# Rotary sine product in a second buffer, and the attention-output copy placed behind the exponentials

## The edit

The sine product goes to R2 and R2B in turn. The wait of VectorE for GpSimd's add moves from ahead of the sine product to ahead of the product with the inverse norms, which reads the add's result. In ScalarE's step the copy of the attention output moves from ahead of the four exponentials to behind them; the exponentials now follow the squares.

```diff
+        R2B = sb("R2B", [P, CB, 256])
...
-            COSk, SINk, R1k = (COSL, COSL1), (SINL, SINL1), (R1, R1B)
+            COSk, SINk, R1k, R2k = (COSL, COSL1), (SINL, SINL1), (R1, R1B), (R2, R2B)
...
                         if there(g + 3) and not feed_forward_at(g - 1):
                             squares(g + 3)
-                        if there(g - 2):
-                            l, b, pair, c = where(g - 2)
-                            act.wait_ge(o_ps.sem, o_ps.take())
-                            nc.scalar.activation(
-                                OTS[:, pair, c * CB * P:(c + 1) * CB * P]
-                                .rearrange("p (j t q) -> p t j q", j=CB, t=2),
-                                PO[:, :, 0:P].rearrange("p t (j q) -> p t j q", j=CB), ACT.Copy)\
-                                .then_inc(o_free.sem, 1)
                         if there(g):
                             act.wait_ge(nmx_in.sem, nmx_in.take())
...
                             ex.then_inc(sc_free.sem, 1)
+                        if there(g - 2):
+                            l, b, pair, c = where(g - 2)
+                            act.wait_ge(o_ps.sem, o_ps.take())
+                            nc.scalar.activation(
+                                OTS[:, pair, c * CB * P:(c + 1) * CB * P]
+                                .rearrange("p (j t q) -> p t j q", j=CB, t=2),
+                                PO[:, :, 0:P].rearrange("p t (j q) -> p t j q", j=CB), ACT.Copy)\
+                                .then_inc(o_free.sem, 1)
...
-                        if there(g + 1):
-                            dve.wait_ge(rr_in.sem, rr_in.take())
                         if there(g + 2):
                             nc.vector.tensor_tensor(
-                                R2s[:, :, :, :, :].rearrange("p j g v d -> p (j g) v d"),
+                                R2s[g % 2].rearrange("p j g v d -> p (j g) v d"),
...
                         if there(g + 1):
+                            dve.wait_ge(rr_in.sem, rr_in.take())
                             nc.vector.scalar_tensor_tensor(QKg[(g + 1) % 2], RN[:, (g + 1) % 2, :].unsqueeze(2)
...
-                            nc.gpsimd.tensor_tensor(RR[:, :, :], R1k[(g + 1) % 2][:, :, :], R2[:, :, :],
+                            nc.gpsimd.tensor_tensor(RR[:, :, :], R1k[(g + 1) % 2][:, :, :], R2k[(g + 1) % 2][:, :, :],
```

More of the change, by code:

```diff
@@ L404, in mixed_layers_kernel @@
             VX = XB[:, :, 0:256].rearrange("p c (j n) -> p c j n", j=CB)
-            COSk, SINk, R1k = (COSL, COSL1), (SINL, SINL1), (R1, R1B)
+            COSk, SINk, R1k, R2k = (COSL, COSL1), (SINL, SINL1), (R1, R1B), (R2, R2B)
             SINs = [t[:, :, :].rearrange("p t (g v d) -> p t g v d", v=2, d=DH // 2) for t in SINk]
-            R2s = R2[:, :, :].rearrange("p j (g v d) -> p j g v d", v=2, d=DH // 2)
+            R2s = [t[:, :, :].rearrange("p j (g v d) -> p j g v d", v=2, d=DH // 2) for t in R2k]
             RRg = RR[:, :, :].rearrange("p j (g d) -> p (j g) d", d=DH)
```

## The computation

```python
def attn_layer(x, Wqkv, qs, ksc, Wo):          # 16 heads of 64, window 32
    qkv = x @ Wqkv
    q, k, v = (sh(t) for t in jnp.split(qkv, 3, -1))
    q = l2norm(q) * qs
    k = l2norm(k) * ksc
    q = q * cos * scale + rotate_half(q) * sin * scale
    k = k * cos * inv + rotate_half(k) * sin * inv
    out = local_attention(q, k, v)             # banded softmax(8 q k^T) v, 64 keys for each window of 32
    return out.transpose(0, 2, 1, 3).reshape(b, n, INNER) @ Wo

for i in range(DEPTH):
    x = attn_layer(shift_tokens(x), ...) + x
    x = ffn_layer(shift_tokens(x), ...) + x
```

## The kernel as it stood

| what | value |
|---|---|
| time, median of 3 runs | 2404.41 us (2404.14 to 2408.71) |
| profiled execution: its own time, its span | 2399.0 us, 2397.2 us |
| PE, DVE, ACT, POOL busy | 1998.2, 1799.2, 1509.4, 1241.7 us (83%, 75%, 63%, 52% of the span) |
| an undisturbed step, L591 to L591 | 1001.65 to 1005.26 us: 3.61 us |
| its exponentials, first start to the next QKT copy | 1002.06 to 1003.25 us: 1.19 us |
| start of QKT to start of XB, in it and in the first step behind a feed-forward part | 0.67 us (1003.25, 1003.92) and 0.48 us (1066.20, 1066.68) |
| feed-forward part: first L608 to the next L591 behind it | 1034.13 to 1070.27 us: 36.14 us |
| a step with a `shift_out`, L591 to L591 | 1073.88 to 1078.08 us: 4.20 us |
| a period of 32 steps with its feed-forward part, first L894 to first L894 | 912.19 to 1061.52 us: 149.33 us |

### Its profile

One profiled execution on the slowest core, in us unless ns is written; L12 is line 12 of the kernel. 1 busy time (PEld: TensorE's weight loads), 2 busy tenths in 40 slices (PEclk: granted clock), 3 DMA queues, 4 the chain that ended last, 5 costly groups with the idle time before them and its releaser, 6 DMA issues. The chain is left out here.

```text
span 2397.2 us, 81172 instructions
## 1 busy us (share of the span) xinstructions
PE 1998.2 (83%) x33532; PEld 1487.1 (62%) x33532; DVE 1799.2 (75%) x3984; ACT 1509.4 (63%) x5193; POOL 1241.7 (52%) x869
## 2 busy tenths in 40 slices
PE   5549999999999999999999999999999964763377
PEld 2337767577685776857767577675776732432255
DVE  4669879688796987969879698796977836685754
ACT  2238768587785877858778587785877823451122
POOL 1138757477573775837757377673765701221000
PEclk8679999999999999999999999999999986885699
DMA  2011111111111111111111111111110100001000
GB/s 96 0 36 39 33 31 47 43 44 33 31 51 42 43 31 33 49 42 43 31 33 52 38 44 30 33 53 38 39 31 27 38 3 12 1 0 54 0 0 17
DMA packets 86557, 80.34 MB, mean 34 GB/s; under 512 B 15040, under 2 KB 82624, under 8 KB 85568
## 3 DMA queue, kind: packets, MB, share of 16 engines
q1 hardware_dynamic: 86208, 75.37, 10.9%
HBM read 25.51 MB, written 1.05 MB: 11 GB/s over the span
## 5 line engine op out<-in xcount | busy, mean ns | idle before, releaser
L1009 POOL TENSOR_TENSOR RN<-N,minus_half 128x8 f32<-128x8 f32 x384 | 632.5, 1647 | 181.7 <-DVE N L936 181.7
L834 ACT ACTIVATE PB<-PS,NMX 128x64 f32<-128x64 f32 x1536 | 458.8, 317 | 1.0 <-DVE NMX L958 0.3
L591 PE MATMUL PS<-WQ,XS 128*128 128x256 f32 x1536 | 434.6, 406 | 15.3 <-SPq L539 12.7
L834 ACT ACTIVATION_READ_ACCUMULATOR PB<-PS,NMX 128x1 f32 x1536 | 325.5, 212 | 0.0
L1004 POOL TENSOR_TENSOR RR<-R1B,R 128x512 f32<-128x512 f32 x192 | 244.7, 1275 | 147.7 <-DVE QK L967 147.7
L1004 POOL TENSOR_TENSOR RR<-R 128x512 f32<-128x512 f32 x192 | 244.7, 1274 | 137.2 <-DVE QK L967 137.2
L736 PE MATMUL PS<-XB,VS 64*64 64x32 f32 x6144 | 212.4, 223 | 107.4 <-ACT XB L817 99.1
L591 PEld LDWEIGHTS PS<-WQ,XS 128*128 128x128 f32 x1536 | 261.3, 190 | 52.1 <-SPq L539 13.0
L736 PEld LDWEIGHTS PS<-XB,VS 64*64 64x64 f32 x6144 | 180.3, 133 | 158.8 <-issue 148.8
L967 DVE SCALAR_TENSOR_TENSOR QK<-RN,RR 128x512 f32<-128x512 f32 x384 | 261.7, 682 | 0.0
L824 ACT ACTIVATE BIG<-PS 128x256 f32<-128x256 f32 x384 | 147.2, 383 | 180.1 <-PE PS L736 180.1
(11 more groups left out here) (213 smaller groups left out, 3641.6 us busy)
## 6 DMA issues: line engine op xcount, KB each, us to landing
VS<-XB SPq DMA_DIRECT2D x384, 96.0 KB, 2.1
VS<-XB SPq DMA_DIRECT2D x288, 32.0 KB, 2.0
WQ<-in_wqkv SPq DMA_DIRECT2D x40, 192.0 KB, 2.4
WO<-in_wo SPq DMA_DIRECT2D x6, 512.0 KB, 3.8
BIG<-in_wgu SPq DMA_DIRECT2D x1, 2048.0 KB, 8.8
W<-in_w SPq DMA_DIRECT2D x6, 341.0 KB, 4.1
WQ<-in_wqkv SPq DMA_DIRECT2D x1, 1536.0 KB, 12.0
QKS<-in_qks SPq DMA_DIRECT2D x6, 256.0 KB, 3.4
```

The source lines that it names most:

```text
L591: mm = nc.tensor.matmul(PQ[:, m % 2, j * 256:(j + 1) * 256], XSb[b][:, t0:t0 + P], WQ[:, pair * 384:pair * 384 + 256], start=True, stop=True)
L834: ex = nc.scalar.activation(PB[:, g % 2, u, :], SC[:, h, DH * t:DH * t + DH], ACT.Exp, bias=NMX[:, u:u + 1], accum_out=PSUMS[:, g % 2, u:u ...
L1009: nc.gpsimd.tensor_tensor(RN[:, g % 2, :], N2[:, g % 2, :], minus_half[:, :], ALU.pow)
```

## A guess before measuring

TensorE was taken to set the pace, 3.61 us per undisturbed step. Saving 0.8 us in each of 10 periods and losing 0.1 in each of the last layer's 2 gave 8 us less: 2396.5 us, range 2390 to 2405.

## On the chip

About level: a run takes 0.34% less time than it did.

| kernel | median, runs | ratio to before, 95% interval |
|---|---|---|
| before | 2404.89 us (8) | |
| after | 2396.73 us (8) | 0.9966, 0.9957 to 0.9976 |

The change makes the kernel 0.34% faster, 8.2 us. The profiled execution after took 2397.5 us (span 2395.7), that of before 2399.0 (2397.2).

A forecast was written before the change was run, and what follows sets the result against it.

The forecast's parts named there:

- TensorE sets the pace of an ordinary step: Undisturbed step: ScalarE can be free at about 6.5, before the QKT copy at 6.86; step stays at 3.61 us.
- The gain lies in the steps with a shifted-output copy: Steps where a 0.63 us copy makes ScalarE late, 4.20 instead of 3.61 us: saves 0.8 us in each of 10 periods.
- the slack of 0.18 us: ScalarE's copy to XB, undisturbed step: starts 0.48 us after the QKT copy where nothing holds it, so 0.18 us to spare.
- 0.18 us for each of the two copies: The two shifted-output copies of a period: about 0.18 us of delay left for each, with exponentials 0.6 us earlier.
- 0.10 us for the first step behind the feed-forward part: The output copy there is no longer hidden in a wait: 0.10 us more, about 0.1 lost in each last-layer period.
- the second buffer and the moved wait: VectorE's wait for GpSimd's add does not bind, as the add ends well before its reader; R2B worth about nothing.
- The strongest way to the other side: Maxima come later too: 0.28 us of copy less 0.18 of slack on some 370 steps, 2440 us; slower given 0.06.

## Afterwards

### Why the prediction was right

Forecast were 2396.5 us; 2396.7 were measured. The main cause of the gain: moving the output copy behind the exponentials moved ScalarE's wait for TensorE from the middle of its step to the end, where the 20 shifted-output copies of the program can use it. In the two steps of a period that hold such a copy, the time beyond 3.61 us fell from 0.59 and 0.72 us to 0.21 or 0.31 and 0.32 us, 7.2 us over ten periods. Some 1.6 us net come from the two ends of the pipeline, which the forecast left out; that it met the median within 0.2 us is luck.

**TensorE sets the pace of an ordinary step: right.** The forecast was that ScalarE's freed time would buy nothing there, since the copy to XB starts right behind TensorE's value projection. The step is 3.61 us before and after, with the same 0.28 us of TensorE idle ahead of the product with the values. The exponentials did start earlier against TensorE: 0.41 us behind the projection of queries and keys before (1005.67 and 1005.26), 0.30 us ahead of it after (1005.78 and 1006.08), 0.7 us in all, where 0.6 were forecast. ScalarE spent it on the output copy, which now stands behind the exponentials, and on its 0.33 us wait for the transposes; VectorE, too, now waits 0.40 us for the scores. ScalarE's busy time even rose, from 1509.4 to 1524.5 us.

**The gain lies in the steps with a shifted-output copy: right, and shown by taking the copies away.** Without them the kernel before takes 2392.0 us, 14.3 us less, the steps that held them take 3.61 us, and the change is left with 3.0 of its 8.2 us, of which 1.6 lie at the ends of the pipeline. The size can be followed through the step. The QKT copy starts 1.60 us behind the projection of queries and keys in an ordinary step. In the two steps with a shifted-output copy it started 0.77 and 0.90 us later than that before, since ScalarE had spent its slack in the middle of the step, waiting for TensorE ahead of the output copy; after, it starts 0.49 and 0.50 us later. Of each delay 0.17 or 0.18 us are made up further on, because the copy to XB then follows 0.50 or 0.49 us behind the QKT copy and not 0.67: this is the slack of 0.18 us that the forecast had read. What is left is 0.59 and 0.72 us before, 0.31 and 0.32 after.

The Trainium skill, in Perfetto Trace Analysis, section Optimization Strategy, says that a kernel can have several regimes in which the most contended engine changes. The trace before agrees: in an ordinary step of 3.61 us TensorE is the busier of the two, 3.33 us to ScalarE's 3.16, and in the two steps with a shifted-output copy, of 4.20 and 4.33 us, it is ScalarE, 3.77 and 3.88 us to TensorE's 3.41 and 3.40.

**The terms that were off are small.** The forecast left 0.18 us for each of the two copies and 0.10 us for the first step behind the feed-forward part, 0.46 us a period, so a gain of 0.8; measured are 0.59 us (5.9 in ten periods) and a gain of 0.72. The 0.10 us was to come in every period, also in the two of the last layer; it shows in one place only, where a step behind a feed-forward part takes 3.94 or 3.95 us in place of 3.67 in all three profiles with the copy moved: the output copy holds the QKT copy up there, the scores wait 0.42 us for it in place of 0.15, and 0.28 us are lost. So these steps gave 7.2 us less the 0.28, and not 8.

**The ends of the pipeline were put at nothing, and they are not nothing.** The forecast held the second buffer and the moved wait for worth about nothing, from an undisturbed step, and there that is right. At the start of the pipeline, where GpSimd's add is what VectorE waits for, the moved wait saves 0.90 us: the first six steps take 21.00 or 21.01 us in the three profiled kernels with it and 21.90 or 21.91 in the five without. At the end, where TensorE has no more queries and keys to project, a step takes 3.14 us in place of 3.41; there ScalarE had waited 0.87 us ahead of the output copy. That saves 0.95 us, 0.68 with the copy moved alone. With the 7.2 us and the 0.28 lost this makes 8.8 by step lengths; the median's 8.2 has an interval of 5.8 to 10.3.

**What stays open.** With the copy moved alone the kernel took 2396.6 us, 9.7 less than before in that series, although VectorE then waits 65.4 us in 371 steps for GpSimd's add. With two buffers and the old wait and copy the ratio was 0.9998 (0.9989 to 1.0008). With buffers and moved wait together, and the copy at its old place, it was 0.9982 (0.9972 to 0.9993), 3.9 us, of which the start of the pipeline explains 0.9. Whether the moved wait has a further effect or the series differ by chance stays open; single profiles of one kernel vary by as much through late steps.

**The strongest way to the other side did not happen.** It was that the maxima would come later too and the copy would then delay every step, to 2440 us. The maxima start 0.59 us behind the start of TensorE's scores after as before, and after the exponentials follow 0.45 us behind the maxima's start.

### What to carry to other kernels

In this pipeline, where one engine sets the pace, the place of another engine's wait inside its step mattered and not its length (0.38 and 0.33 us): the wait in the middle of ScalarE's step couldn't be used by the work behind it, while the wait moved to the end takes up part of the work that comes only in some steps. Look for the steps that are longer than the others (starts of one instruction, step by step) before you cost a change by the ordinary step: here ordinary steps gained nothing, 20 of 384 gained 7.2 us, and the first and last few gained 1.9. The second buffer with its moved wait, which removes 65 us of waiting from VectorE, was worth nothing where VectorE waits for the scores a little later anyway, and 0.9 us where it doesn't, at the start.

### What the runs showed beside

Some steps are long in one profile and not in another. In the longest ones TensorE waits for the semaphore that says that the shifted values have landed. One of these, timeline after:

```profile
409.31 1.13 PE L592 MATMUL PS<-WQ,XS 128*128 128x256 f32 x4
...
412.60 0.20 PEld L683 LDWEIGHTS PS<-ident,PB 128*128 128x128 f32 x2 [1.96 <-SPq L559]
412.60 0.44 PE L683 MATMUL PS<-ident,PB 128*128 128x128 f32 x2 [1.72 <-SPq L559]
```

That step took 5.55 us in place of 3.61. The same step was late, 5.3 to 6.7 us, in all three profiles with the moved wait and in none of the other five; whether the moved wait brings it about isn't settled. Past the first five steps, all late steps without a `shift_out` sum to 0.1 us (before), 6.6 (after, with the 3.95 us step in it), 3.8 (the copy alone) and 6.3 us (buffers and wait alone, where a feed-forward step was 0.7 us late besides). The time ahead of the first projection also varies, from 157.3 to 159.5 us in the eight profiles. So a difference of some us between two profiled executions of this kernel says nothing until the regular steps are compared. TensorE's granted clock was 1.00, its upper level of 2.4 GHz, from 161.6 to 1922.9 us before and from 163.5 to 1924.8 us after, so the lengths of the steps compared here aren't the clock's; the first 4 us of the pipeline ran at 0.50 (1.2 GHz) in both. With buffers and wait alone it fell to 0.50 once more, from 413.0 to 416.4 us, in the longest late step (6.68 us), after TensorE had waited 1.92 us.
